# Transformer block with modulated layer norms: where the next input's statistics, centring, transposes and rests stand among the attention heads

## The diff under test

On VectorE three of four statistics go from the end of step 4 into step 3, between the masks and the reciprocal, and the fourth with the aggregation to the same place in step 4. The centring goes from the end of step 6 to that place in steps 5 and 6, two tiles each, and the two rests from the end of step 10 to that place in steps 10 and 11. TensorE's eight transposes of the next input go from the end of step 8 to behind the queries and keys. ScalarE takes them from PSUM before it rounds the turned probabilities of step 8, not at the step's end, and rounds the transposed input in step 9 ahead of the turned probabilities, not in step 10 behind them. No operation is added or left out.

```diff
--- before.py
+++ after.py
@@ -87,7 +87,11 @@
     CHUNKS = 4
     CHUNK = H * D // CHUNKS
 
-    XIN_AT, MEASURE_AT, CENTER_AT, TURN_AT, SPLIT_AT = 1, 4, 6, 8, 10
+    XIN_AT, TURN_AT, SPLIT_AT = 1, 8, 10
+    MEASURE_TILES = {3: (0, 1, 2), 4: (3,)}
+    MEASURED_AT = 4
+    CENTER_TILES = {5: (0, 1), 6: (2, 3)}
+    REST_CHUNK = {SPLIT_AT: 0, SPLIT_AT + 1: 1}
     GATE_AT, RESIDUAL_AT, STORE_AT = 2, 3, 5
     WV_AT = (0, 1, 3, 4)
     WO_AT = (2, 5, 6, 7)
@@ -334,7 +338,7 @@
                     pool.wait_ge(acc_gated, b + 1)
                     pool.wait_ge(xres_loaded, b * DMA_INC)
                     pool.tensor_tensor(y[:], y[:], xres[:], ALU.add).then_inc(x1_ready, 1)
-                if h == MEASURE_AT:
+                if h == MEASURED_AT:
                     layer_norm_rstd(b + 1)
                 if first:
                     for k in range(1, CHUNKS):
@@ -404,12 +408,18 @@
                                    accum_out=row_sum[:, t:t + 1]).then_inc(p_exp, 1)
                 if not last or h < H - 1:
                     qk_evacuate(i + 1)
+                if h == TURN_AT:
+                    if last:
+                        act.wait_ge(mod_ready, 2)
+                        ht_evacuate(b + 1, V_BANK, 2 * DC, slice(0, 1))
+                    else:
+                        ht_evacuate(b + 1, V_BANK, 0, slice(b + 1, b + 2))
+                if h == SPLIT_AT - 1:
+                    ht_round(b + 1, 1 - n)
                 if h >= 1:
                     round_turned(i - 1, b, h - 1)
                 elif not first:
                     round_turned(i - 1, b - 1, H - 1)
-                if h == SPLIT_AT:
-                    ht_round(b + 1, 1 - n)
                 if not first or h >= 2:
                     z_evacuate(i - 2)
                 if h % 2:
@@ -417,12 +427,6 @@
                         act.wait_ge(v_psum, i + half)
                         act.activation(v[0][:, 2 * half:2 * half + 2, :].rearrange("p t n -> p (t n)"),
                                        psum[:, V_BANK[half], :], ACT.Copy).then_inc(v_hi, 1)
-                if h == TURN_AT:
-                    if last:
-                        act.wait_ge(mod_ready, 2)
-                        ht_evacuate(b + 1, V_BANK, 2 * DC, slice(0, 1))
-                    else:
-                        ht_evacuate(b + 1, V_BANK, 0, slice(b + 1, b + 2))
                 if first:
                     for k in range(CHUNKS):
                         if h == WV_AT[k]:
@@ -446,24 +450,26 @@
 
         @block.vector
         def _(dve):
-            def layer_norm_statistics(b):
+            def layer_norm_statistics(b, tiles=range(NT)):
 
                 dve.wait_ge(x_loaded, b * DMA_INC + DMA_INC)
-                for t in range(NT):
+                for t in tiles:
                     dve.bn_stats(stats[:, t, :], xin[:, t, :]).then_inc(ln_chain, 1)
-                alone(dve, ln_chain, b * 2 * NT + NT)
-                for t in range(NT):
-                    dve.bn_aggr(mv[:, t, :], stats[:, t, :]).then_inc(ln_chain, 1)
-                dve.wait_ge(ln_chain, b * 2 * NT + 2 * NT)
-                dve.tensor_scalar(mv[:, :, 1], mv[:, :, 1], LN_EPS, None, ALU.add).then_inc(ln_var, 1)
-
-            def layer_norm_apply(b):
+                if NT - 1 in tiles:
+                    alone(dve, ln_chain, b * 2 * NT + NT)
+                    for t in range(NT):
+                        dve.bn_aggr(mv[:, t, :], stats[:, t, :]).then_inc(ln_chain, 1)
+                    dve.wait_ge(ln_chain, b * 2 * NT + 2 * NT)
+                    dve.tensor_scalar(mv[:, :, 1], mv[:, :, 1], LN_EPS, None, ALU.add).then_inc(ln_var, 1)
+
+            def layer_norm_apply(b, tiles=range(NT)):
 
                 dve.wait_ge(ln_rstd, b + 1)
-                for t in range(NT):
+                for t in tiles:
                     last = dve.tensor_scalar(xin[:, t, :], xin[:, t, :], mv[:, t, 0:1], rstd[:, t:t + 1],
                                              ALU.subtract, ALU.mult)
-                last.then_inc(ln_ready, 1)
+                if NT - 1 in tiles:
+                    last.then_inc(ln_ready, 1)
 
             def ht_rest(b, n, c):
 
@@ -550,6 +556,12 @@
                         scale=1.0, scalar=HUGE, op0=ALU.add, op1=ALU.min,
                         accum_out=neg_max[:, t:t + 1]).then_inc(s_masked, 1)
 
+                if h in MEASURE_TILES:
+                    layer_norm_statistics(b + 1, MEASURE_TILES[h])
+                if h in CENTER_TILES:
+                    layer_norm_apply(b + 1, CENTER_TILES[h])
+                if h in REST_CHUNK:
+                    ht_rest(b + 1, 1 - n, REST_CHUNK[h])
                 dve.wait_ge(p_exp, i * NT + NT)
                 dve.reciprocal(inv_sum[:], row_sum[:]).then_inc(sum_inv, 1)
                 more = not last or h < H - 1
@@ -571,13 +583,6 @@
                         out = v[1][:, 2 * half:2 * half + 2, :].rearrange("p t n -> p (t n)")
                         hi = v[0][:, 2 * half:2 * half + 2, :].rearrange("p t n -> p (t n)")
                         dve.tensor_tensor(out, psum[:, V_BANK[half], :], hi, ALU.subtract).then_inc(v_split, 1)
-                if h == MEASURE_AT:
-                    layer_norm_statistics(b + 1)
-                if h == CENTER_AT:
-                    layer_norm_apply(b + 1)
-                if h == SPLIT_AT:
-                    for c in range(DC):
-                        ht_rest(b + 1, 1 - n, c)
                 if first and h == 0:
                     weights_lo(dve, 0, wv_hi, wv_flat, wv_split)
 
@@ -713,8 +718,11 @@
                     if not last:
                         pe.wait_ge(ht_split, b * DC + 2 * DC)
                         queries_keys(i + 1, 1 - n)
-                elif True:
+                else:
                     queries_keys(i + 1, n)
+                if h == TURN_AT:
+                    pe.wait_ge(s_masked, i * NT + NT)
+                    layer_norm_transposes(b + 1, V_BANK)
                 if not first or h >= 3:
                     if first and h >= 3 and (h - 3) % (H // CHUNKS) == 0:
                         pe.wait_ge(wo_split[(h - 3) // (H // CHUNKS)], 1)
@@ -729,9 +737,6 @@
                     if first and h // 2 % (PAIRS // CHUNKS) == 0:
                         pe.wait_ge(wv_split[h // 2 // (PAIRS // CHUNKS)], 1)
                     values(i, h // 2, n)
-                if h == TURN_AT:
-                    pe.wait_ge(s_masked, i * NT + NT)
-                    layer_norm_transposes(b + 1, V_BANK)
                 if first and h in GATES_AT:
                     pe.wait_ge(s_masked, i * NT + NT)
                     gates_to_all(GATES_AT.index(h))
```

## The computation

```python
h = _layernorm(x, axis=-1) * (1 + ca) + sa
# attention: q, k, v = h W_Q, h W_K, h W_V for each head
scores = jnp.einsum('bhse,bhme->bhsm', q, k) * scale      # causal mask
pattern = jax.nn.softmax(scores, axis=-1)
z = jnp.einsum('bhsm,bhme->bhse', pattern, v)
out = jnp.einsum('bhse,hde->bsd', z, W_O)
x = x + ga * out
h = _layernorm(x, axis=-1) * (1 + cb) + sb
x = x + gb * ffn(h)                                       # 6 routed and 2 shared experts
```

## Baseline

| | |
|---|---|
| median of 3 runs | 1594.96 us (1592.88 to 1596.07) |
| profiled execution, its own time | 1596.74 us, span 1594.7 us |
| granted TensorE clock, mean | 0.989 of full speed |
| PE (matmul) busy | 1529.7 us, 96% |
| VectorE busy | 1056.4 us, 66% |
| ScalarE busy | 900.6 us, 56% |
| GpSimd busy | 1030.8 us, 65% |
| rest of z, 128x512 from PSUM, VectorE | 684 ns each |
| split of the turned probabilities, GpSimd | 2958 ns each |
| rounding of the same, ScalarE | 1273 ns each |

### Profiler output for the unedited kernel

How to read it: one execution, slowest core, us unless ns; L and a number is a source line. 1 busy time by engine, 2 the same in 40 slices (tenths; PEclk the granted TensorE clock), 3 DMA queues, 4 the chain that set the end, 5 groups by cost and what they waited for, 6 DMA issues and landing times. The chain is left out here.

```text
span 1594.7 us, 27504 instructions
## 1 busy us (share of the span) xinstructions
PE 1529.7 (96%) x9432; PEld 1371.6 (86%) x9432; DVE 1056.4 (66%) x2866; ACT 900.6 (56%) x1907; POOL 1030.8 (65%) x1007
## 2 busy tenths in 40 slices
PE   7899999999999999999999999999999958999998
PEld 5788998899889988988899889988988847888887
DVE  5677677767776777677767766776677554566643
ACT  4665656556665666556555666565656543454442
POOL 3887777677767767786777677767776623343432
PEclk9999999999999999999999999999999978999999
DMA  6554555444544454454445444544454431222221
GB/s 249 160 157 144 180 160 161 133 133 146 176 133 140 147 167 133 146 162 136 142 150 163 141 133 146 159 133 153 145 162 134 143 109 61 83 95 92 80 97 49
DMA packets 172573, 220.58 MB, mean 138 GB/s; under 512 B 12346, under 2 KB 168034, under 8 KB 172178
## 3 DMA queue, kind: packets, MB, share of 16 engines
q1 hardware_dynamic: 172434, 218.84, 43.5%
HBM read 126.42 MB, written 92.37 MB: 137 GB/s over the span
## 5 line engine op out<-in xcount | busy, mean ns | idle before, releaser
L326 POOL TENSOR_SCALAR probs<-probs,inv_sum 128x512 f32<-128x512 f32 (+3 forms) x512 | 264.9, 538 | 299.9 <-DVE inv_sum L554 299.9
L403 ACT ACTIVATE probs<-probs,neg_max 128x512 f32<-128x512 f32 (+3 forms) x512 | 281.9, 552 | 252.9 <-DVE neg_max L547 252.8
L313 POOL TENSOR_TENSOR pt_lo<-pt_lo,pt_hi 128x1280 fp32r<-128x1280 f32 x128 | 378.6, 2958 | 15.0 <-ACT pt_hi L378 14.3
L523 DVE STREAM_TRANSPOSE blocks<-probs 128x384 f32<-128x384 f32 (+2 forms) x640 | 236.5, 415 | 3.7 <-POOL probs L326 3.0
L378 ACT ACTIVATE pt_hi<-pt_lo 128x1280 fp32r<-128x1280 f32 x128 | 162.9, 1273 | 125.0 <-DMA pt_lo<-p_dram 124.8
L547 DVE CUSTOM_DVE_ANT_0 probs<-psum,mask 128x512 f32<-128x512 f32 (+3 forms) x512 | 221.8, 484 | 9.4 <-PE psum L600 7.9
L600 PE MATMUL psum<-ht_hi,ws_hi 128*128 128x512 f32 x512 | 202.4, 395 | 0.0
L600 PE MATMUL psum<-ht_lo,ws_hi 128*128 128x512 f32 x512 | 202.0, 394 | 0.0
L600 PE MATMUL psum<-ht_hi,ws_lo 128*128 128x512 f32 x512 | 201.8, 394 | 0.0
L600 PE MATMUL psum<-kt_hi,qt_hi 128*128 128x512 f32 (+3 forms) x512 | 172.5, 337 | 23.4 <-DVE v_lo L573 17.4
L307 POOL TENSOR_TENSOR ws_lo<-wqk,ws_hi 128x512 fp32r<-128x512 f32 x128 | 165.3, 1292 | 19.5 <-POOL ws_hi L305 3.5
(11 more groups left out here) (169 smaller groups left out, 3964.6 us busy)
## 6 DMA issues: line engine op xcount, KB each, us to landing
p_dram<-blocks SPq DMA_DIRECT2D x128, 640.0 KB, 3.1
pt_lo<-p_dram SPq DMA_DIRECT2D x512, 160.0 KB, 3.0
f_wb<-w_dram SPq DMA_DIRECT2D x16, 768.0 KB, 5.3
xin<-in_x SPq DMA_DIRECT2D x8, 512.0 KB, 4.7
xres<-in_x SPq DMA_DIRECT2D x8, 512.0 KB, 5.1
x_dram<-y SPq DMA_DIRECT2D x8, 512.0 KB, 4.2
xin<-x_dram SPq DMA_DIRECT2D x8, 512.0 KB, 4.3
xres<-x_dram SPq DMA_DIRECT2D x8, 512.0 KB, 4.7
```

The lines of the kernel that those rows point to most:

```text
L313: pool.tensor_tensor(flat[1], flat[1].bitcast(F32), flat[0], ALU.subtract).then_inc(pt_split, 1)
L326: pool.tensor_scalar(row, row, inv_sum[:, t:t + 1], 1.0, ALU.mult, ALU.mult).then_inc(p_norm, 1)
L403: act.activation(row, row, ACT.Exp, bias=neg_max[:, t:t + 1], scale=-1.0, accum_out=row_sum[:, t:t + 1]).then_inc(p_exp, 1)
L523: dve.transpose(blocks[:, :, first:first + 3 * (count - 1) + 1:3, :].rearrange("p c j q -> p j c q"), probs[:, at:at + count * P].rearrang ...
```

## A guess before measuring

The prediction took TensorE to set the time in attention. Its three idle stretches, 1.77 us a batch times eight, made 14.2 us, nearly all expected back: 1581.0 us, range 1575.5 to 1588.0.

## On the chip

Change in run time: -1.1%.

The changed kernel takes 1577.1 us (median, 1575.69 to 1580.76) against 1594.89 us: ratio 0.9888, 95% interval 0.9871 to 0.9905, so 17.8 us faster. The profiled execution took 1576.89 us, its span 1574.8 us.

What follows compares the result with a forecast made beforehand.

Steps and rivals of the forecast that it cites:

- the three idle stretches: TensorE in attention: idle 0.31, 0.61 and 0.85 us per batch, read as the heads behind steps 4, 6 and 10.
- the 1.77 us: TensorE's idle time per batch in attention, times eight 14.2 us, of which nearly all was expected back.
- a few waits among the 18: TensorE's value-rest waits, 17.4 us as upper bound: a few pieces were put down to weight preparation in the first batch.
- the wait for the exponentials: VectorE before every reciprocal: 1.29 us per head, in which all moved pieces were to fit, the reciprocal moving little.
- The price of a piece: VectorE's moved work: three statistics 1.23 us, two centrings 0.80 us, a rest of 128x512 about 0.7 us.
- The rival: Transposes awaited by ScalarE delay GpSimd and TensorE every batch: 28 us lost against 14 won, about 1609 us; slower 0.05.
- the 3.5 us a batch: Estimated delay from transposes (2.2 us) with the two evacuations, passed through GpSimd to TensorE; GpSimd's idle time should absorb most.

## Afterwards

### Why the prediction was right, with one stretch misread and one term too small

**The main cause.** The change gained 17.8 us (1594.89 to 1577.1, ratio 0.9888, 0.9871 to 0.9905) because VectorE no longer does the next input's statistics, centring and rests at the end of a step, where they made it 2.1, 3.1 and 3.3 us late for the next head's masks and, a head on, late for the value rests for whose banks TensorE's scores wait. TensorE's wait for those rests fell from 17.4 to 4.6 us, and 16 of its 18 pieces had stood behind the centring and the rests. With VectorE's pieces moved alone, and the transposes left in their old place, the kernel took 1578.22 us (0.9894). With unused VectorE work of those three lengths put into the changed kernel at those three places it took 1593.42 us (0.997, 0.9958 to 0.9981). So lateness of these lengths makes about three quarters of the loss (0.82 of 1.12 per cent); what makes the remaining quarter stays open.

**Which waits.** The prediction took the three idle stretches of TensorE in a batch for the heads behind steps 4, 6 and 10. That held for steps 6 and 10: in the timeline before, the 3.09 us of centring and the 3.34 us of rests stand right ahead of late masks, and the matmuls that waited for a value rest follow a head later, with gaps of 0.61 and 0.85 us. It failed for step 4: the 0.31 us came from the one batch that was read, and the other seven batches have no wait for a value rest behind step 4 and two of about 0.9 us behind steps 6 and 10 (1.2 in some). That the 1.77 us of that batch still stand near the 1.79 us of the batch before it (0.88 and 0.91) was luck. With unused work of 2.05 us at the end of step 4 and shorter work than before at the two other places, one wait of 0.31 us in the whole trace stood behind step 4. What moving the statistics alone is worth no run separates. Of the first batch's preparation of weights the prediction expected a few waits among the 18; it was one, of 1.97 us.

**The place.** It said that the work fits into the wait for the exponentials. That held in effect: the wait fell from 164.6 to 119.5 us. That all pieces fit was too strong. In step 5 the centring waits there for GpSimd's reciprocal deviation (12.0 us in 9 pieces), which delays the reciprocal of the sums; TensorE did not pay for it, its idle time in 160 us of a batch being 0.08 us. With the pieces whole between masks and reciprocal of steps 4, 6 and 10 the kernel was as fast (1575.67 us, 0.9885); with them spread over six steps but at the steps' ends it took 1624.0 us (1.018). So it is the place, not the spreading.

**The price of a piece.** The prediction priced a rest at about 0.7 us and a centring at 0.40. For the new place that is near: with the pieces whole between masks and reciprocal the means were 751 and 491 ns. In the kernel before they were 1748 and 914 ns: at a step's end centring and rests stood until GpSimd's split of 2.96 us was over. The prediction had read the median of the centring (402 ns) and passed over the maximum of 2533 ns beside it, so the hold-up has no place in it. The Trainium skill, page "SBUF — State Buffer", section "Who interferes with whom", says that VectorE's second SBUF port pair is GpSimd's, held exclusively, and that an operation with two SBUF inputs (against a GpSimd operation that reads SBUF), or one in a two-port mode, blocks against it, while one with a single SBUF input outside those modes does not. The trace agrees for the rests (two SBUF inputs), which stood, and for the statistics, of which four took 1.39 us while a split ran. Centring stood too; that it ran in a two-port mode no run here shows. The hold-up was the larger share of the loss: with unused VectorE work as long as the pieces without it the kernel took 1584.02 us (0.9917), with work as long as the pieces with it 1593.42 us.

**The sum.** Three stretches of 1.77 us in all, times eight, gave 14.2 us and the forecast of 1581.0; measured were 17.8. The mis-sized term is the 1.77 us. Over the six batches between the first and the last residual addition a batch took 154.55 us before and 152.52 after, so 2.03 us less. Of these 1.70 us are idle time of TensorE, close to the term, and 0.33 us lay in records called busy, which the sum did not count: the same 5810 matmuls counted 916.0 us before and 914.0 after, and a matmul right behind a wait was recorded with 0.44 us where others of its size took 0.34. Six batches make 12.2 us. The other 4.9 us of the attention's 17.1 lie in front of the first of these additions (3.7) and behind the last (1.2). In front TensorE's one wait for the gates fell from 2.9 to 0.9 us, which the sum had left out; as it lay between 1.5 and 3.7 us in the profiles of the other variants, that this comes from the change is not shown. Some of the profile's larger difference, 2.8 us, lies behind the attention and goes with a granted clock of 0.83 in place of 0.68.

**The other side.** The rival was that the transposes, now waited for by ScalarE ahead of its rounding, would delay GpSimd and TensorE, to about 1609 us. That did not come: with the transposes and their evacuation moved alone the kernel took 1593.7 us (0.9989, 0.9977 to 1.0002). GpSimd's waits for ScalarE's rounding of the turned probabilities came to 17.5 us in place of 14.3, so little of the 3.5 us a batch that the rival reckoned with reached GpSimd. That it was GpSimd's idle time that took it up is not shown.

### What to carry to other kernels

Work that nobody needs at once belongs where its engine waits anyway in every iteration, here between the masks and the reciprocal, and it is worth asking in the same breath whether the neighbouring engine is idle there too. An operation whose maximum or mean stands far above its median may be held up, as the centring was: look up in the timeline what the other engine was doing, before the median is used as its price. Cutting such work into smaller pieces without moving it can make things worse, since each piece can pay the hold-up again. One batch's idle stretches are a sample: look at the waits of several batches before they are put down to single steps, and count a stall by the period of a batch and not by recorded idle time alone.

### What the runs showed of the hardware

VectorE's centrings and rests, whose operands lie in SBUF, stood until GpSimd's operation ended: four centrings and two rests begun during splits of 2.96 and 2.94 us ended within 0.3 us of the split's end plus their free durations. With the pieces spread over step ends, rests of 0.69 us reached a mean of 2665 ns, and an addition over 128x4, 0.17 us elsewhere, took 1.92 us and ended 0.03 us behind the end of a split. Statistics, 412 ns, kept their duration in the same place. With unused statistics of 3.03 and 3.35 us there TensorE's waits came back.
